# One more 512-column matmul of weights against ones in each group of a mixture of 64 experts

**Profiler page.** One profiled execution on the slowest core, in us unless ns is written; L12 is line 12 of the kernel. 1 busy time (PEld: TensorE's weight loads), 2 busy tenths in 40 slices (PEclk: granted clock), 3 DMA queues, 4 the chain that ended last, 5 costly groups with the idle time before them and its releaser, 6 DMA issues.

```text
span 1045.8 us, 14016 instructions
## 1 busy us (share of the span) xinstructions
PE 683.2 (65%) x3861; PEld 444.6 (43%) x3862; DVE 638.2 (61%) x1745; ACT 306.8 (29%) x730; POOL 312.6 (30%) x290
## 2 busy tenths in 40 slices
PE   0447367887878868888693668434699979993000
PEld 0214124535344344353450234131598878983000
DVE  4355988787987897879877977867511211215111
ACT  0322052263343622534330433111233323330000
POOL 0046550000000000000000077720477357734774
PEclk9977776986988969979795687655555656555555
DMA  2953310000001000000000020010234334432111
GB/s 54 378 114 61 64 17 1 21 1 21 1 0 22 1 1 21 1 1 1 1 1 0 1 105 27 25 27 0 57 107 110 90 88 107 112 92 77 37 35 38
DMA packets 80752, 49.98 MB, mean 48 GB/s; under 512 B 54592, under 2 KB 73408, under 8 KB 79552
## 3 DMA queue, kind: packets, MB, share of 16 engines
q1 hardware_dynamic: 72512, 40.99, 14.9%
q0 software_dynamic: 8192, 8.40, 3.0%
HBM read 17.87 MB, written 23.10 MB: 39 GB/s over the span
## 4 chain that ended last, share of the span: by engine, by line
PE 47%; DVE 26%; issue 10%; ACT 7%; POOL 6%; SPq 2%; DMA 1%; DVEq 0%; POOLq 0%; ACTq 0%
PE wide L699 11%; PE outp L922 11%; POOL idx_all L516 6%; PE wide L798 5%; DVE ht L1124 4%; PE outp L730 3%; PE outp L825 3%; PE outp L782 3%; PE outp L829 3%; PE wide L720 2%; DVE xca L1023 2%; PE wide L722 2%; DVE xn L1025 2%; ACT xt L540 1%; PE trp L688 1%
## 5 line engine op out<-in xcount | busy, mean ns | idle before, releaser
L504 POOL DMA_INDIRECT xs_dram<-xn_all,x_rows x128 | 129.3, 1010 | 544.6 <-DVEq L1254 506.2
L1297 DVE TENSOR_TENSOR ering<-outp,idx_all 128x64 f32<-128x64 f32 x256 | 39.4, 216 | 166.9 <-PE outp L922 166.9
L922 PE MATMUL outp<-moe_w,ht 128*128 x512 | 116.4, 406 | 17.0 <-issue 8.5
L798 PE MATMUL wide<-ffn_wd,ht 128*128 128x512 f32 x256 | 118.9, 614 | 1.7 <-DVEq L1105 1.7
L922 PEld LDWEIGHTS outp<-moe_w,ht 128*128 128x128 f32 x512 | 108.3, 313 | 24.1 <-issue 24.1
L650 ACT ACTIVATE ht<-wide,moe_b 128x128 f32<-128x128 f32 x256 | 73.2, 368 | 152.5 <-PE wide L699 148.3
L688 PE MATMUL trp<-ident,xs 128*128 128x128 f16 x384 | 37.4, 259 | 107.0 <-DVEq L1050 51.0
L699 PE MATMUL wide<-ering,moe_w 128*128 128x128 f16 x768 | 96.3, 297 | 11.0 <-DVEq L1247 5.1
L540 ACT ACTIVATE xt<-trp 128x512 f16<-128x512 f16 (+1 forms) x56 | 34.4, 662 | 213.5 <-PE trp L688 213.5
L699 PEld LDWEIGHTS wide<-ering,moe_w 128*128 x768 | 87.2, 145 | 17.6 <-issue 12.9
L688 PEld LDWEIGHTS trp<-ident,xs 128*128 128x128 f16 x384 | 29.7, 117 | 119.8 <-issue 118.9
(11 more groups left out here) (203 smaller groups left out, 1183.6 us busy)
## 6 DMA issues: line engine op xcount, KB each, us to landing
xs_dram<-xn_all SPq DMA_DIRECT2D x8, 1024.0 KB, 15.2
ys_dram<-ering SPq DMA_DIRECT2D x64, 128.0 KB
idx_all<-idx_dram SPq DMA_DIRECT2D x8, 512.0 KB, 5.5
h_all<-in_L_ffn_W SPq DMA_DIRECT2D x8, 512.0 KB, 7.1
xs_dram<-xn_all,x_rows POOLq DMA_INDIRECT x128, 2.1
idx_all<-in_L_ffn_b SPq DMA_DIRECT2D x1, 2048.0 KB, 7.6
out<-h_all SPq DMA_DIRECT2D x8, 256.0 KB, 2.6
ering<-xs_dram SPq DMA_TRANSPOSE x64
```

The source lines that it names most:

```text
L504: pool.indirect_dma_start(out=xs_dram[half][:, :], out_offset=bass.IndirectOffsetOnAxis(ap=x_rows[half][:, k, t:t + 1], axis=0), in_=xn_al ...
L798: last = pe.matmul(wide[t % 4][:, :], ht[:, parity(q), c, t * P:(t + 1) * P], ffn_wd[:, c, :, :].rearrange("p e d -> p (e d)"), start=(c = ...
L922: last = pe.matmul(outp[o][:, j * D:(j + 1) * D], hbt[u][:, j * P:(j + 1) * P], moe_w2[:, bass.ds(e, 1), :].rearrange("p a n -> p (a n)"), ...
```

**Old kernel.**

| what | value |
|---|---|
| time, median of 3 runs | 1045.3 us (1044.86 to 1046.49) |
| profiled execution: its own time, its span | 1047.63 us, 1045.8 us |
| TensorE matmul busy | 683.2 us (65%) |
| VectorE busy | 638.2 us (61%) |
| ScalarE busy, GpSimd busy | 306.8 us, 312.6 us |
| mean granted TensorE clock | 0.726 of 2.4 GHz |
| granted clock, 750 to 800 us | 0.57 |
| granted clock, 400 to 550 us | 0.89 |

**Reference program.**

```python
logits = xf @ Wr + br
topk_logits, topk_idx = jax.lax.top_k(logits, TOP_K)          # TOP_K = 2
gates = jax.nn.softmax(topk_logits, axis=1)
combine = jnp.zeros((T, E), xf.dtype).at[jnp.arange(T)[:, None], topk_idx].add(gates)
out = jnp.zeros((T, W2.shape[-1]), xf.dtype)
for e in range(E):                                            # E = 64
    h = jax.nn.relu(xf @ W1[e] + b1[e])                       # 64 -> 128
    y = h @ W2[e] + b2[e]                                     # 128 -> 64
    out = out + combine[:, e:e + 1] * y
```

**Change tried.** Ahead of the wait for a group's rows, right after the four expert numbers are read, TensorE multiplies a 128 x 128 tile of ones by 512 columns of BF16 weights (the first part of the first four experts' up weights) into a PSUM bank that this stage does not otherwise use. Nothing reads the result. Nothing else changes; there are 64 such matmuls, with one weight load each.

```diff
                 def up_projection(g):
                     u = g.place()
                     es = held[u] = experts(pe, half, g)
+                    pe.matmul(trp[0][:, :], ones[:, :], moe_w1[:, 0, 0:GROUP, :].rearrange("p e n -> p (e n)"),
+                              start=True, stop=True)
                     pe.wait_ge(xbt_loaded[u], g.landed(half))
                     for j, e in enumerate(es):
```

**Predicted.** It took TensorE's array, mostly at 1.2 GHz, to bound the experts' stage: 0.43 us a group less about 0.25 us of covered stalls left 0.18 us, 12 us in all, mixed with the higher clock to about 8: 1053 us, range 1036 to 1067.

**Effect.** The edit hardly moved the run time (-0.18%).

The changed kernel takes 1044.14 us (median of 20 runs) against 1045.73 us before (20 runs). The ratio is 0.9982 with a 95% interval of 0.9974 to 0.9991, so it is 0.9 to 2.7 us faster, where about 8 us more were forecast. The profiled execution took 1043.93 us with a span of 1042.0 us, against 1047.63 us before; that execution of the kernel before was 1.9 us above its median. The mean granted clock went from 0.726 to 0.789.

The account below looks back on a forecast made before the run.

Parts of the forecast that it names:

- What bounds the stage: Experts' stage: TensorE's array bounds it, mostly at 1.2 GHz, with 2.99 us in a group where nothing stalls.
- the array's short waits for issue: Experts' stage at the lower clock: issue running ahead during the long matmul may cover stalls of about 0.25 us a group.
- The size of the added work: Each of 64 groups: 512 columns cost about 0.43 us at the lower clock, about 0.21 us at the higher.
- The clock: Experts' stage: denser work may raise the clock more often; lower and higher clock mix, giving about 8 us more.
- 8 of the 12 us: Experts' stage: 0.18 us a group left after covered stalls is 12 us; mixing with the higher clock leaves about 8.
- The other side: Experts' stage: clock high in most groups, each falls about 0.3 us, 19 us back, 1026 us; faster had chance 0.22.

**Why the prediction was wrong.**

**What bounds the stage: taken wrongly.** The prediction took TensorE's array at 1.2 GHz for the bound of the experts' stage, 2.99 us in a group without a stall, and the array's short waits for issue (the time that its sequencer needs to hand it the next instruction) for an addition of about 0.25 us that might be covered. From there it counted 0.18 to 0.43 us a group for 512 more columns. The bound was the issue itself, at 3.15 to 3.19 us a group (a round of four groups took 12.60 us at the higher clock and 12.75 us at the lower), and the waits were its mark. Four more expert numbers read ahead of each group, which is issue work alone, cost 14.4 us without the extra matmul (1045.13 to 1059.54 us, clock 0.50) and 15 us with it (1044.14 to 1059.09 us, where a lower clock had a part in it). Reading the numbers once in four groups took 10 us off in both kernels, 1034.90 and 1034.47 us. At the lower clock the array had about 0.2 us a group to spare: with 256 extra columns, 0.21 us a group at a clock of about 0.60, the kernel took 1044.72 us, no change. This error alone does not make the 8 us, since the sum had taken the waits off the cost, at about the size that they had.

**The size of the added work: right, but paid only where the clock stays low.** The prediction had 0.43 us for 512 columns at the lower clock and 0.21 us at the higher. The changed kernel shows 0.43 and 0.21 us from the extra matmul's start to the next one. With the extra matmul cut to one row the clock stayed at 0.50 and the time was 1074.05 us, 29 us more; by an estimate 7 us of that belong to the one-row form, which takes 0.54 us to the next matmul in place of 0.43 (64 x 0.11). So 512 columns go beyond what the array has to spare at 1.2 GHz: in the changed kernel 3.46 us passed from one down projection to the next where the clock was low, against 3.19 us on average before.

**The clock: the step of the sum that failed.** The prediction expected the lower and the higher clock to mix, and so kept 8 of the 12 us that 0.18 us in each of 64 groups come to. That the clock might rise was right in direction, but far too small in share: the granted clock of the stage went from 0.58 to 0.90. There a round of four groups took 12.60 us with the extra columns, against 12.75 us before. The array's waits for issue took them in. By an estimate from rows at a clock of 1.00, it needs 0.94 us for a down projection, 0.21 us for the extra matmul and 0.69 us for an up projection that issue does not hold up, 1.84 of the 3.15 us of a group; even 1024 extra columns, at a clock of 0.99, left the kernel at 1042.68 us. So in the profiled executions the 58 groups up to the last three down projections of each half took 183.70 us before and 183.83 us after: the columns cost 0.1 us there, not 8.

**The other side: named, and too large.** The strongest rival said that the clock would stay high and each group fall by 0.3 us, to 1026 us in all. The clock did stay high, but a group fell by 0.04 us ((12.75 - 12.60) / 4), since the issue work did not change.

**Where the 1.6 us came from: shown in part.** The prediction put nothing for the one place in the stage where the array is the bound at the higher clock too: the three down projections in a row at the end of each half, with no up projection and no register read between them. Their 24 matmuls fell from 5.33 to 3.32 us at the end of the first half and from 5.38 to 3.31 us at the end of the second, 4.1 us in all, because the clock was high there. In the two profiled executions this is the whole difference: 0.1 us more in the groups, 0.3 us more between the halves, 4.1 us less at the ends, and 1047.63 against 1043.93 us. With the extra matmul in the last six groups of each half alone, the kernel took 1041.68 us, and the same program without any 1044.37 us: 2.7 us for twelve extra matmuls. The medians of the change differ by 1.6 us only, since the profiled execution of the kernel before was 1.9 us above its median. What was shorter in its other executions no trace shows. The ends alone do not settle a median either: with 256 extra columns they took 3.21 us each in the profiled execution, and the median was that of the kernel before. The extra matmul cut to 16 columns made the kernel 4 us slower (1049.33 us), at a clock of 0.50; how much of that is its two instructions and how much the lost clock was not separated.

**In one sentence.** The added matmul made the kernel 1.6 us faster instead of 8 us slower because the stage was bound by TensorE's issue and not by its array: the columns raised the granted clock from 0.58 to 0.90, ran there in the array's waits for issue at next to no cost, and the array-bound ends of the halves gained from the clock.

**What to carry to other kernels.**

When a stage shows TensorE busy 95% of the time at a clock of 0.58 and yet waits of 0.3 to 0.7 us for issue, find the bound by adding issue work alone and array work alone: here 0.26 us of register reading a group showed almost in full (14.4 of 16 us), and 0.21 us of matmul not at all. A rise of the clock is worth only what the array-bound stretches can take of it, so look for those first and try the added work there alone (1041.68 us, against 1044.37 us without it). The gain lay in issue: one register read in place of six, with matmuls queued ahead of it, took the kernel to 1029.69 us.

**What the runs showed of the hardware that was not expected.**

- A read of numbers into TensorE's registers takes its time by the number: 333 ns for 4, 592 ns for 8 and 1846 ns for 24. Merging reads saves little but what stands around them.
- At a granted clock of 1.00, an up projection of twelve matmuls took 0.69 us to the start of the next down projection where issue had run ahead (766.03 to 766.72 us in the changed kernel), and 1.66 us where it had not (880.77 to 882.43 us), with no wait on data in either.
- A matmul over one row of 512 columns kept TensorE's matmuls busy for 90.00 of 90 us and the clock was 0.50; with 128 rows they were busy for 79.75 us and it was 0.90. The Trainium skill, "TensorE: Matmul & The Clock Gate", section "What's actually happening", says that "the default state is throttled, and activity releases the throttle". The changed kernel agrees in that its clock rose from 0.58 to 0.90 with the added matmul; the one-row run does not follow from the sentence, and the busy time of the profile did not tell which run would have the higher clock.
